# Attention and mixture of experts on one core: routing weights spread by DMAs, groups unrolled in a new order

## What was changed

- In group 0 TensorE still spreads the weights, into `pR` as before. In the groups 1 to 3 the weights are transposed as f32, 16 rows are copied to SBUF, stored to a DRAM scratch (`route_dram`), and each slot's two rows are read back by two DMAs, each copied to 64 partitions of `routes`. Two parts of each weight are made in group 0 alone.
- `up` times silu(`gate`) goes to `routes` in group 0 and to `pR` later (before: to SBUF, `gated`); `apply_route` multiplies `pR` by `routes`.
- The 0/1 matrix is made on the chip from the identity; its load and that of a 16-bit identity are gone.
- The hardware loops are gone; all groups are written out, each engine with a new order.
- The first group's layernorms and attention are worked in two halves of two batches. The gate and up weights are loaded and split as a first quarter and the rest. `ctx_t` comes in three loads.
- `act` has 4 buffers instead of 8, `xH` and `xL` two groups instead of four. There are 14 warm-up products instead of 22.
- The output transposes go to `pY` instead of `pA`.

```diff
-    WARM = [14, 2, 1, 2, 2, 1, 2]
-    GBUF = 4
     ABUF = 8
+    FBUF = 4
...
+        routeT = sb("routeT", [E, 2, T], f32)
+        routes = sb("routes", [128, SLOTS, T], f32)
+        route_dram = nc.dram_tensor("route_dram", (NG, E, T), f32, kind="Internal").ap()
...
+            def store_route(g):
+                sp.wait_ge(rt_ok, g + 1)
+                sp.dma_start(route_dram[g], routeT[:, g % 2, :]).then_inc(st_r, 16)
+
+            def spread_route(g, s):
+
+                sp.wait_ge(st_r, 16 * g)
+                sp.wait_ge(act_ok, (g - 1) * SLOTS + s + 1)
+                for a in range(2):
+                    sp.dma_start(routes[a * M:(a + 1) * M, s, :],
+                                 route_dram[g, 2 * s + a:2 * s + a + 1, :].to_broadcast([M, T])).then_inc(ld_r[s], 16)
...
-            sp.dma_start(wraw[:, 0], w_gate).then_inc(ld_w[0], 16)
...
+            sp.dma_start(wraw[:, 0, 0:W0], w_gate[:, 0:W0]).then_inc(ld_w0[0], 16)
+            sp.dma_start(gwT[:, :], gate_t).then_inc(ld_gw, 16)
+            sp.dma_start(wraw[:, 0, W0:], w_gate[:, W0:]).then_inc(ld_w[0], 16)
...
+            store_route(1)
+            spread_route(1, 0)
...
+            spread_route(1, 7)
+            store_route(2)
+            spread_route(2, 0)
+            spread_route(2, 1)
+            store(0, 4, 1)
...
             def route_evac(g):
...
+                if g == 0:
+                    a.copy(routeT0[:, :], pA[:, :]).then_inc(rt_ok, 1)
                 else:
+                    a.copy(routeT[:, g % 2], pA[0:E, :]).then_inc(rt_ok, 1)
...
+            def gate_up(n):
+                v.wait_ge(silu_ok, n + 1)
+                v.wait_ge(up_ps, n + 1)
+                if n < SLOTS:
+                    v.tensor_tensor(routes[:, n], pU[n % 2][:, :], silu_s[:, n % 2], ALU.mult).then_inc(gated_ok, 1)
+                else:
+                    v.wait_ge(act_ok, n - 1)
+                    v.tensor_tensor(pR[n % 2][:, :], pU[n % 2][:, :], silu_s[:, n % 2], ALU.mult).then_inc(gated_ok, 1)
+
+            def apply_route(n):
+
+                v.wait_ge(gated_ok, n + 1)
+                if n < SLOTS:
+                    v.wait_ge(r_ps, n + 1)
+                else:
+                    v.wait_ge(ld_r[n % SLOTS], 32 * (n // SLOTS))
+                if n >= FBUF:
+                    v.wait_ge(actL_ok, n - FBUF + 1)
+                v.tensor_tensor(act[:, n % FBUF], pR[n % 2][:, :], routes[:, n % SLOTS], ALU.mult).then_inc(act_ok, 1)
...
-            with pe.Fori(0, NG - 1) as g:
-                slots(g, True)
-            slots(NG - 1, False)
+            keep_warm(12)
+            transposes0(0)
+            transposes0(1)
+            attend0(0)
+            attend0(1)
+            attend_out0(0)
+            attend_out0(1)
+            transposes1(1)
+            transposes1(2)
+            keep_warm(2)
+            attend(1)
...
+            gate(8)
+            shared(1, pU[0])
+            gate(9)
+            gate(10)
+            route_transposes(1)
+            down(2)
+            spread_route(6)
+            spread_route(7)
+            down(3)
+            ln2_transposes(2)
+            up(8)
+            up(9)
+            gate(11)
+            up(10)
+            logits(2)
+            down(4)
+            down(5)
+            down(6)
+            down(7)
+            up(11)
+            gate(12)
+            out_transposes(0)
```

More of the change, by code:

```diff
@@ L197, in xattn_moe_kernel @@
         up_ps = sem("up_ps")
+        spread_ok = sem("spread_ok")
         r_ps = sem("r_ps")
+        st_r = sem("st_r")
+        ld_r = [sem(f"ld_r{s}") for s in range(SLOTS)]
         silu_ok = sem("silu_ok")
@@ L210, in xattn_moe_kernel, with n_ev, cols @@
         st_out = sem("st_out")
[L212 to L222, removed]
+        def n_ev(g, half=1):
+            return half + 1 if g == 0 else g + 2
+        def cols(half):
+            return slice(half * HT, (half + 1) * HT)
+        W_SH, W_G0, W_U0, W_G, W_U, W_SHD, W_D = 1, 2, 3, 4, 5, 6, 7
         block = es.enter_context(nc.Block())
@@ L255, in _ @@
[L255 to L258, removed]
+            sp.dma_start(wraw[:, 2], w_down).then_inc(ld_w[2], 16)
+            store_route(1)
+            spread_route(1, 0)
+            spread_route(1, 1)
+            spread_route(1, 2)
+            spread_route(1, 3)
+            spread_route(1, 4)
+            spread_route(1, 5)
@@ new lines, in _ @@
+            spread_route(1, 6)
+            spread_route(1, 7)
[3 more added lines that the diff above has]
+            store(0, 4, 1)
+            spread_route(2, 2)
+            spread_route(2, 3)
+            spread_route(2, 4)
+            spread_route(2, 5)
+            spread_route(2, 6)
+            spread_route(2, 7)
+            store(4, 8, 2)
+            store_route(3)
+            spread_route(3, 0)
+            spread_route(3, 1)
+            spread_route(3, 2)
@@ L259, in _ @@
+            spread_route(3, 3)
+            spread_route(3, 4)
+            spread_route(3, 5)
+            spread_route(3, 6)
+            spread_route(3, 7)
+            store(8, 12, 3)
+            store(12, 14, 4)
+            store(14, 16, 5)
             sp.wait_ge(st_out, 16 * (NG + 1))
@@ L270, in chain, with constants, ln1_scales0 @@
                 pool.wait_ge(pool_seq, seq[0])
[L272 to L279, removed]
+            def constants():
+                chain(pool.memset(mhalf[:, :], -0.5))
+            def ln1_scales0(half):
+                b0, b1 = 2 * half, 2 * half + 2
+                pool.wait_ge(mv1_ok, n_ev(0, half))
+                chain(pool.tensor_scalar(ve1[:, b0:b1], mv1[:, b0:b1, 1], EPS, None, op0=ALU.add))
+                pool.tensor_tensor(rs1[:, b0:b1], ve1[:, b0:b1], mhalf[:, 0:2], ALU.pow).then_inc(rs1_ok, 1)
@@ new lines, in spread_matrix, with w_lo @@
+            def spread_matrix():
+                pool.wait_ge(ld_eye, 16)
+                pool.tensor_tensor(spread[:, :, :, :].rearrange("p s a m -> p (s a) m"),
+                                   identf[:, 0:E].unsqueeze(2).to_broadcast([128, E, M]),
+                                   identf[:, E:2 * E].unsqueeze(2).to_broadcast([128, E, M]),
+                                   ALU.add).then_inc(spread_ok, 1)
+            def w_lo(lo, raw, hi, which):
+                pool.wait_ge(whi_ok, which)
@@ new lines, in _ @@
+            sh_lo(0, wlo_ok, W_U)
+            w_lo(shdL[:, :], shd[:, :], shdH[:, :], W_SHD)
+            w_lo(wL[:, 2], wraw[:, 2], wH[:, 2], W_D)
+            act_lo(0)
+            act_lo(1)
+            x_lo(1)
+            act_lo(2)
+            act_lo(3)
+            ln2_scales(2)
+            act_lo(4)
+            act_lo(5)
+            act_lo(6)
+            act_lo(7)
+            sh_lo(1, actL_ok, 8)
+            act_lo(8)
+            act_lo(9)
+            ln2_scales(3)
+            x_lo(2)
@@ new lines, in _ @@
+            act_lo(10)
+            act_lo(11)
+            act_lo(12)
+            act_lo(13)
+            act_lo(14)
+            act_lo(15)
+            sh_lo(2, actL_ok, 16)
+            act_lo(16)
+            act_lo(17)
+            act_lo(18)
+            act_lo(19)
+            x_lo(3)
+            act_lo(20)
+            act_lo(21)
+            act_lo(22)
+            act_lo(23)
+            sh_lo(3, actL_ok, 24)
+            act_lo(24)
+            act_lo(25)
+            act_lo(26)
+            act_lo(27)
@@ L430, in _ @@
+            evac0(0)
+            evac0(1)
             w_hi(shH[:, :], shraw[:, :], ld_sh)
[L431 to L432 removed]
+            gelu0(0)
+            gelu0(1)
+            ln1_apply(2)
             evac(1)
[L434 to L437 removed]
+            evac(2)
@@ L479, in _ @@
-            with a.Fori(0, NG - 1) as g:
-                slots(g, True)
-            slots(NG - 1, False)
+            silu(2)
+            silu(3)
+            silu(4)
+            ln2_evac(1)
+            act_hi(0)
+            act_hi(1)
+            silu(5)
+            x_hi(1)
+            act_hi(2)
+            act_hi(3)
+            silu(6)
+            logit_silus(1)
+            silu(7)
+            silu(8)
+            sh_silu_(1, pU[0])
+            ln2_apply(2, 0, 2)
+            route_evac(1)
@@ new lines, in _ @@
+            act_hi(4)
+            ln2_apply(2, 2, 4)
+            act_hi(5)
+            silu(9)
+            act_hi(6)
+            sh_hi(1)
+            ln2_evac(2)
+            act_hi(7)
+            silu(10)
+            silu(11)
+            y_copy(0)
+            act_hi(8)
+            x_hi(2)
+            logit_silus(2)
+            act_hi(9)
+            silu(12)
+            act_hi(10)
+            silu(13)
+            act_hi(11)
+            silu(14)
+            act_hi(12)
+            silu(15)
@@ new lines, in _ @@
+            silu(16)
+            sh_silu_(2, pU[0])
+            ln2_apply(3, 0, 2)
+            route_evac(2)
+            ln2_apply(3, 2, 4)
+            sh_hi(2)
+            ln2_evac(3)
+            act_hi(13)
+            act_hi(14)
```

(281 more changed lines are left out.)

905 lines of the change are left out of this document (422 added, 483 removed).

## The computation

```python
def reference(x, ctx, gate_w, w_gate, w_up, w_down, ws_gate, ws_up, ws_down):
    # x: 16 batches x 128 tokens x 128; ctx: 16 x 77 x 128; 16 experts of width 64, f32
    h = einsum('eth,efh->etf', layernorm(x), ctx)          # per batch
    x = x + einsum('etf,efh->eth', gelu(h), ctx)
    t = layernorm(x).reshape(-1, 128)                      # 2048 tokens
    scores = sigmoid(t @ gate_w.T)
    topk_w, topk_idx = top_k(scores, 2)
    topk_w = topk_w / (topk_w.sum(-1, keepdims=True) + 1e-20) * 2.5
    route = zeros((T, E)).at[arange(T)[:, None], topk_idx].set(topk_w)
    g = einsum('th,ehm->etm', t, w_gate)
    u = einsum('th,ehm->etm', t, w_up)
    eo = einsum('etm,emh->eth', silu(g) * u, w_down)
    routed = einsum('te,eth->th', route, eo)
    shared = silu(t @ ws_gate) * (t @ ws_up) @ ws_down
    return x + (routed + shared).reshape(x.shape)
```

## Baseline

| what | before |
|---|---|
| time, median of 3 (lowest to highest) | 131.31 us (129.7 to 131.51) |
| profiled execution: its time, its span | 130.31 us, 128.5 us |
| TensorE busy (share of the span), instructions | 111.8 us (87%), 530 |
| VectorE busy | 91.8 us (71%) |
| GpSimd busy | 71.5 us (56%) |
| ScalarE busy | 66.3 us (52%) |
| mean granted TensorE clock | 0.96 |
| moved by DMAs, mean rate | 5.33 MB, 42 GB/s |

### One profiled run, no edit

The page is one execution under the profiler, slowest core; times in us unless marked ns, Lnnn a source line. Parts: engine busy times, 40 slices in busy tenths (PEclk is TensorE's granted clock), DMA queues, the critical chain, the costliest instruction groups (busy, mean ns, idle before and its releaser), DMA issues.

```text
span 128.5 us, 1998 instructions
## 1 busy us (share of the span) xinstructions
PE 111.8 (87%) x530; PEld 88.4 (69%) x532; DVE 91.8 (71%) x272; ACT 66.3 (52%) x122; POOL 71.5 (56%) x80
## 2 busy tenths in 40 slices
PE   6763794699979999969999995999999699999991
PEld 2232783697758888657788884878888478888881
DVE  2785279864997699772987898369799854975612
ACT  4022836362569735447775443778554364736310
POOL 5357259380509889428079873524987625474610
PEclk9999779856999999999999999999999999999999
DMA  3889950000000000000020000002000000200002
GB/s 75 259 259 325 235 156 9 0 5 0 0 0 0 0 3 0 5 5 0 0 82 0 0 0 0 0 0 82 0 0 0 0 0 0 82 0 0 0 0 82
DMA packets 3142, 5.33 MB, mean 42 GB/s; under 512 B 630, under 2 KB 1654, under 8 KB 3136
## 3 DMA queue, kind: packets, MB, share of 16 engines
q1 hardware_dynamic: 3136, 5.27, 13.9%
HBM read 4.22 MB, written 1.05 MB: 41 GB/s over the span
## 4 chain that ended last, share of the span: by engine, by line
PE 53%; DVE 21%; issue 13%; DMA 6%; SPq 3%; ACT 2%; DVEq 1%
DMA wraw<-in_w_gate 6%; PE pU L771 4%; PE pU L773 4%; PE pU L772 4%; PE pR L802 4%; PE pG L771 3%; PE pR L743 3%; PE pG L773 3%; PE pG L772 3%; PE pA L758 3%; DVE xn L500 3%; PE pY L819 3%; PE pY L820 3%; PE pY L826 3%; DVE rparts L598 3%
## 5 line engine op out<-in xcount | busy, mean ns | idle before, releaser
L326 POOL TENSOR_TENSOR actL<-act,actH 128x512 fp32r<-128x512 f32 x30 | 38.7, 1290 | 30.3 <-ACT actH L418 29.8
L609 DVE TENSOR_TENSOR gated<-pU,silu_s 128x512 f32<-128x512 f32 x32 | 22.0, 690 | 18.1 <-PE pU L773 10.5
L412 ACT ACTIVATE silu_s<-pG 128x512 f32<-128x512 f32 x32 | 19.1, 596 | 23.0 <-PE pG L773 23.0
L617 DVE TENSOR_TENSOR act<-pR,gated 128x512 f32<-128x512 f32 x32 | 21.6, 684 | 1.4 <-PE pR L802 0.7
L418 ACT CAST actH<-act 128x512 fp32r<-128x512 f32 x30 | 18.4, 615 | 0.5
L771 PE MATMUL pG<-xH,wH 128*128 (+1 forms) x32 | 13.0, 406 | 0.0
L802 PE MATMUL pR<-routeT,spread 128*128 128x512 f32 x32 | 12.6, 398 | 0.3 <-issue 0.3
L771 PE MATMUL pU<-xH,wH 128*128 (+1 forms) x32 | 12.8, 401 | 0.0
L773 PE MATMUL pG<-xH,wL 128*128 (+1 forms) x32 | 12.7, 396 | 0.0
L773 PE MATMUL pU<-xH,wL 128*128 (+1 forms) x32 | 12.6, 394 | 0.0
L772 PE MATMUL pG<-xL,wH 128*128 (+1 forms) x32 | 12.6, 394 | 0.0
(11 more groups left out here) (120 smaller groups left out, 217.0 us busy)
## 6 DMA issues: line engine op xcount, KB each, us to landing
xs<-in_x SPq DMA_DIRECT2D x3, 256.0 KB, 4.9
out_dram<-xs SPq DMA_DIRECT2D x3, 256.0 KB, 2.2
wraw<-in_w_gate SPq DMA_DIRECT2D x1, 512.0 KB, 7.2
wraw<-in_w_up SPq DMA_DIRECT2D x1, 512.0 KB, 12.8
wraw<-in_w_down SPq DMA_DIRECT2D x1, 512.0 KB, 11.7
csT<-in_ctx_t SPq DMA_DIRECT2D x1, 462.0 KB, 9.2
cs<-in_ctx_kv SPq DMA_DIRECT2D x1, 462.0 KB
xs<-in_x SPq DMA_DIRECT2D x2, 128.0 KB, 2.7
```

Source lines behind the costliest of these rows:

```text
L326: pool.tensor_tensor(actL[:, i], act[:, i], actH[:, i].bitcast(f32), ALU.subtract).then_inc(actL_ok, 1)
L412: a.activation(silu_s[:, i], pG[i][:, :], ACT.Silu).then_inc(silu_ok, 1)
L609: v.tensor_tensor(gated[:, (k - 1) % GBUF], pU[i][:, :], silu_s[:, i], ALU.mult).then_inc(gated_ok, 1)
L617: v.tensor_tensor(act[:, j], pR[i][:, :], gated[:, (k - 1) % GBUF], ALU.mult).then_inc(act_ok, 1)
```

## Expected

TensorE was taken to bound the three steady stretches. The sum, 131.3 - 5.6 (products) - 4 (idle) - 2.5 (opening) + 2.5 (VectorE waits) + 0.5 (clock), was given as about 121 us; predicted 121.0 us, range 116.5 to 127.0.

## On the chip

Run time went down by 15.1%.

| what | before | after |
|---|---|---|
| time, median of 4 runs on one chip (lowest to highest) | 130.57 us (129.7 to 131.51) | 110.69 us (110.31 to 111.64) |
| profiled execution: its time, its span | 130.31 us, 128.5 us | 110.31 us, 108.5 us |
| TensorE busy (share of the span), instructions | 111.8 us (87%), 530 | 99.0 us (91%), 498 |
| VectorE busy | 91.8 us (71%) | 87.2 us (80%) |
| moved by DMAs | 5.33 MB | 11.65 MB |

The ratio is 0.8487, 95% interval 0.839 to 0.8584: the kernel is 15% faster, 20 us.

The account below looks back on a forecast made before the run.

Parts of the forecast that it names:

- The opening, put at 2 to 3 us gained and up to 1 us lost to a lower clock: Opening stretch: quarter of the weights first and halves give 2 to 3 us; fewer warm-up products cost up to 1 us.
- one wait in it, ScalarE's for a weight load: Opening: a 7.2 us weight load and its 1.0 us rounding hold ScalarE and the first attention output until 13.8 us.
- fewer warm-up products: Opening: 14 warm-up products instead of 22 may keep the clock low for longer, costing up to 1 us.
- The 24 spreading products that TensorE no longer makes, put at 5.6 us on the path: Groups 1 to 3: eight products fewer each on TensorE, 24 x 0.23 = 5.6 us gained, all on the path.
- The 1.35 us that TensorE idles in a group, about 4 us in all: Three steady groups: some 38 products between weight transposes and first use mostly remove the routing-weight wait, about 4 us.
- VectorE gives back 2 to 3 us: Groups of about 21 us: VectorE, busy 17.5 to 18 us in fixed order, turns 2 to 3 us of gain into waits.
- The trip of the routing weights through DRAM, put at some 6 us against 8.7 us of other work: DRAM store and load, transposes and copy: some 6 us, counted as hidden behind 38 x 0.23 = 8.7 us of products.
- the case in which the weights land late (about 136 us): Groups 1 to 3: first uses wait 5 us each, giving back 15 us, about 136 us; chance of slower 0.08.

## Review

### Why the prediction was wrong

The direction was right and the range missed: 121.0 us, 116.5 to 127.0, were predicted, and 110.7 us measured. One step failed by far, and it is the main cause of what lies outside the range. Besides, the prediction's sum is added up wrongly: 131.3 - 5.6 - 4 - 2.5 + 2.5 + 0.5 is 122.2 us and not 121, so its terms were 11.5 us off and not 10.3.

**The opening, put at 2 to 3 us gained and up to 1 us lost to a lower clock: it is 10.2 us shorter.** The first product of the shared expert, up to which the opening is counted, starts at 19.3 us in place of 29.5. (0.8 us of this are eight small products that only moved behind it; about as much comes back in the first products behind it, which ran at the low clock before.) The prediction saw one wait in it, ScalarE's for a weight load. There were two stalls, and each cost more than its length: TensorE idled from 10.8 to 13.8 us behind ScalarE, and most of 21.5 to 23.5 us behind VectorE. After each it ran at the lower of its two clocks for some microseconds. Windows of the kernel before, each stall and what follows it; the second number is TensorE's busy time, the third from the right the granted clock:

```profile
10.80:13.80 3.00, 0.06 (x2) 0.06 (x1) 0.85 (x7) 1.71 (x3) 2.06 (x5) 1.00 1.08 258
13.80:19.00 5.20, 4.98 (x29) 4.67 (x31) 2.94 (x13) 3.02 (x7) 1.45 (x3) 0.67 0.81 199
21.50:23.50 2.00, 0.06 (x1) 0.00 (x0) 2.00 (x2) 0.00 (x0) 1.89 (x1) 1.00 0.00 0
23.50:29.50 6.00, 5.75 (x28) 5.39 (x30) 4.48 (x17) 3.33 (x5) 2.91 (x5) 0.59 0.01 3
```

At 5.20 x 0.33 and 6.00 x 0.41 the low clock costs 1.7 + 2.5 = 4.2 us there, as much as the idle time that the change removed ahead of that product (9.1 to 5.0 us). That clock stood in the page before, and the prediction took it for something that fewer warm-up products could make worse; with 14 instead of 22 the clock is 1.00 from end to end. The Trainium skill, TensorE: Matmul & The Clock Gate, "What's actually happening", says that the granted clock is one of two levels, 1.2 or 2.4 GHz, and nothing between. By that rule, the trace agrees: eight attention products took 2.06 us where they take 1.05 at full clock, and a window's 0.59 is a mean of both.

The second stall was not seen at all. VectorE's layernorm of group 0 was held by GpSimd, which had begun to subtract the gate and up weights: two of its instructions took up to 2.38 us where they take 0.34. With those subtractions alone moved behind the layernorm the kernel before took 0.968 of its time (0.963 to 0.973), the long instructions were gone, and the shared expert's first product came at 24.9 us, 4.6 us earlier. The Trainium skill, SBUF — State Buffer, "SBUF: two separate sides", calls the port pair that VectorE and GpSimd share an exclusive lock, held for the whole instruction. The trace agrees: the two subtractions ended at 23.40 us, and TensorE transposed what the held instruction had written from 23.54 us on. With ScalarE's rounding of the gate weights moved alone there was no gain (1.0106, 0.997 to 1.0243), since the stall behind VectorE came next; with both moved the shared expert's first product came at 23.4 us, 6.1 of the 10.2 us, and the kernel took 0.9626 of its time (0.9575 to 0.9678). Some of the 6.1 us was lost again behind that product, to two waits and a lower clock, as the subtractions then held VectorE in the routing. The other 4 us of the opening belong to halves, smaller loads, their order and the new order of work together, and were not taken apart.

**The 24 spreading products that TensorE no longer makes, put at 5.6 us on the path: right.** Given back to the changed kernel as products whose result nobody uses, they took 4.8 us by the medians (110.69 to 115.53 us), 6.5 us by the ratios. The changed kernel with the spread given back to TensorE altogether took 115.47 us, once each product stood at a fitting place in the order.

**The 1.35 us that TensorE idles in a group, about 4 us in all: right in size, not shown to be for the reason given.** The prediction had the new order hide the wait for the routing weights. With the hardware loops of the kernel before written out, and the order as it was, a group already fell from 23.7 to 22.37 us and the kernel took 0.966 of its time (0.953 to 0.979). In the loop VectorE lost 0.2 to 0.3 us in front of several products, and by coming later it met a GpSimd subtraction that held the last step of its routing for another 0.85 us (1.07 us where it takes 0.22), on the chain for which TensorE waits. Written out, that step came 0.05 us ahead of the subtraction. Whether the new order would have hidden the wait with the loops kept was not tried, so that the size came out is in part luck. In the changed kernel GpSimd still holds this chain: the last step of group 2's routing takes 1.21 us there in place of 0.23, and TensorE waits 0.47 us for it.

**VectorE gives back 2 to 3 us: did not come.** It is busy 92% of the time in the two stretches read, yet TensorE waits for it just twice in the later groups, 0.7 us in all. The order leaves it enough ahead.

**The trip of the routing weights through DRAM, put at some 6 us against 8.7 us of other work, is hidden: right.** 6.8 us lie between group 1's transposes and the landing of both loads of its first slot, and 7.4 us between the transposes and their use; TensorE waits for no DMA. In the last group two slots had under 0.1 us to spare. 6.3 MB more are moved, at up to about 250 GB/s, and the case in which the weights land late (about 136 us) did not come near.

With the opening at its measured size and no loss to VectorE, the sum is 130.6 - 5.6 - 4 - 10.2 = 110.8 us, against the 110.7 measured; it closes better than its terms are known (4.8 to 6.5 us for the products, 2.7 to 6.1 for the loops by the interval of the ratio). A group agrees: 23.7 - 1.9 - 1.3 = 20.5 us, against about 20.4 in the changed kernel. Half of the gain is the opening, a quarter the spreading products, a fifth the loops and what they brought about.

### What to carry to other kernels

A stall of TensorE costs its length and the low clock behind it; where the page shows a clock under full speed, look for the idle stretch in front of it, and price both. A long GpSimd instruction beside short VectorE instructions with a consumer waiting is such a stall: look at the longest duration in a group, not its mean, and at what GpSimd began just before. It also came and went with 0.05 us of difference in when two engines start, so a small delay on one engine can cost far more than its length. And taking products off TensorE pays their length only where the order keeps TensorE fed: with the same instructions, the place of 24 products in the order was worth 10 us.

### What the runs showed of the hardware

- In a hardware loop VectorE had gaps of 0.21 to 0.35 us in front of products that were gone with the loop written out; with the hold that they brought about it was 1.33 us a group here.
- A VectorE instruction of 0.34 us took 2.38 us beside a GpSimd subtraction of 128x1024, and one of 0.22 us took 1.07 us beside one of 128x512. In the kernel before, each of the 14 VectorE instructions that took over 0.12 us more than the shortest of its line ended 0.03 to 0.09 us after a GpSimd instruction that had begun ahead of it. VectorE's products that read PSUM stayed at 0.69 us beside the same GpSimd instructions.
- One stall removed can be worth nothing: moving ScalarE's rounding took a 2.9 us wait of TensorE away, and the time stayed.
- A DMA that reads one 2 KB row from DRAM into 64 partitions landed 3.0 us after its issue (2.7 to 3.9), and SyncE issued one every 0.57 us or so; 48 of them beside the work slowed no product of TensorE.
